# Attention of a Macaron block: half heads that share one set of keys and values

## The edit

Everything that a head does is now done by half heads of 512 queries, 64 units in all, and the fixed lists of fills give way to a fixed place within the 8 steps of a unit.

- The keys are no longer mapped for each head. The map of the queries and that of the keys are multiplied once (`attn_weights`, within the first mixture), so that a head's queries are mapped by the product and all heads use the common keys. Terms of the key bias that shift a whole row are computed for all heads ahead of attention (`shifts`).
- The values are no longer mapped for each head. Attention sums the common values, and the map of the values is multiplied into the output weights (`out_weights`, after the first mixture). The product of the high part of the probabilities with the values, one matmul of 129 columns before, is now two of 65 and 64.
- A maximum is taken over 1024 scores in one instruction, from a PSUM tile of two banks, and written as 16 bits. Three small matmuls per unit transpose, negate and shift the four columns of maxima; ACT copies the 4 x 128 result to SBUF and a DMA of the SyncE queue writes it as one row into the second operand of the scores (`max_row`).
- DVE divides the sums straight from PSUM; the copy by ACT and the addition by POOL are gone.
- Ahead of attention, 8 common products of queries and keys replace 12 with values, the values get 48 products of 64 columns, the fourth layer norm tile is normalised by DVE rather than POOL, and two and a half units are prepared before the first head starts.

```diff
--- before.py
+++ after.py
...
-        bank = [ctx.enter_context(nc.psum_tensor(f"bank{i}", [P, 512], F32))[:, :] for i in range(6)]
-        duo = ctx.enter_context(nc.psum_tensor("duo", [P, 2, 512], F32))
-        bank += [duo[:, 0, :], duo[:, 1, :]]
+        bank = [ctx.enter_context(nc.psum_tensor(f"bank{i}", [P, 512], F32))[:, :] for i in range(4)]
+        duo = [ctx.enter_context(nc.psum_tensor(f"duo{i}", [P, 2 * 512], F32))[:, :] for i in range(2)]
...
-        PV_AT = [[-7], [-6, -5], [-4], [-3, -2, -1], [], [0], [], [], [1], [2, 3], [4], [], [5], [6], [], [7, 8]]
-        ACC_STEP, ADD_STEP, NORM_STEP = (4, 5, 13)
-        DVE_SPLITS = (10, 13, 15)
-        QK = [f for f, (kind, _) in enumerate(FILLS) if kind in "qk"]
+        UNITS = HALVES * NH
+        TILE_AT, QUERY_AT = (0, 1, 3, 6), 2
+        ASIDE = (4, 7, 10, 13, 16, 19)
+        LAG, NORM_STEP = 5, 7
+        QHI_STEP, QLO_STEP = 3, 4
+        DVE_SPLITS = (2, 10, 13)
...
-            return bank[i if i < 6 else (i - 6) % 5]
-        def extra(i):
-            return bank[5 + i % 3]
+            return bank[i % 4]
+        def extra(c, k):
+            return duo[(c + k) % 2]
...
+            def max_row(u):
+                h, c = divmod(u, HALVES)
+                sp.wait_ge(maxrows_ready, u + 1)
+                sp.dma_start(q2[h % 2][DK:DK + 1, c * TGW:(c + 1) * TGW], maxrows[c][:, :]).then_inc(mrow_in, 16)
...
+            def query_high(u_, h, c, i, b):
+                hq, iq, half = (h + 1, 1 - i, 1) if c == 0 else (h + 2, i, 0)
+                if there(u_ + 1):
+                    act.wait_ge(maxrows_done, u_ + 2)
+                    wait(act, mrow_in, 16 * u_)
+                    act.activation(maxrows[1 - c][:, :], extra(c, 2)[0:TPG, TGW:TGW + P], ACT.Copy).then_inc(maxrows_ready, 1)
+                if there(u_ + 3):
+                    if half == 0:
+                        hx = column(act, hq, b[3])
+                        wait(act, q_lo, HALVES * (hq - 1))
+                        act.activation(hbias[iq][:, :], qbias[:, ds(hx, 1)], ACT.Copy).then_inc(hbias_ready, 1)
+                        act.wait_ge(hbias_ready, hq + 1)
+                    act.wait_ge(q_done, u_ + 4)
+                    act.activation(q1[iq][:, half * TGW:(half + 1) * TGW], extra(c, 2)[:, 0:TGW], ACT.Identity,
+                                   bias=hbias[iq][:, 0:1]).then_inc(q_hi, 1)
...
+            def attn_weights(c):
+                if c == 0:
+                    pe.wait_ge(attn_in, 16 * ATTN_DMAS)
+                if c < 3:
+                    wait(pe, turned_read, c)
+                    for k in range(PAIRS):
+                        last = pe.transpose(bank[7][:, k * DK:(k + 1) * DK], fqkv_32[:, c, k * P:(k + 1) * P],
+                                            ident[0:DK, 0:DK])
+                    last.then_inc(turned_done, 1)
+                elif c < 5:
+                    if c == 3:
+                        pe.wait_ge(turned_read, 3)
+                    else:
+                        pe.wait_ge(gl_split, 1)
+                    r = slice((c - 3) * DK, (c - 2) * DK)
+                    for k in range(PAIRS):
+                        last = pe.matmul(bank[7][:, k * DK:(k + 1) * DK], of_head(0, 2 * k + c - 3), turned[1][r, k, 0, :],
+                                         start=(k == 0), stop=True, skip_group_check=True)
+                    last.then_inc(g_done, 1)
...
+            def out_weights(n):
+                if n == 0:
+                    pe.wait_ge(obias_in, 32)
+                    pe.wait_ge(small_read, 4)
+                wait(pe, fo_low, n - 1)
+                for m in range(4):
+                    h = n // 2 + 2 * (n % 2 * 4 + m)
+                    r = slice(h % 2 * DK, h % 2 * DK + DK)
+                    last = pe.matmul(bank[7 - n % 2 * 2][:, m * P:(m + 1) * P], of_head(2, h),
+                                     fo_32[r, h // 2 * D:(h // 2 + 1) * D], start=(m == 0), stop=True,
+                                     skip_group_check=True)
+                last.then_inc(w_done, 1)
...
+            def v_product(b):
+                for j in range(JB):
+                    t = slice((b * JB + j) * P, (b * JB + j + 1) * P)
+                    mm3(bank[4 + b][:, j * DK:(j + 1) * DK], xh[:, t], xl[:, t], pwh[:, 2, 0, :], pwl[:, 2, 0, :],
+                        start=(j == 0), inc=v_done if j == JB - 1 else None)
...
+            def shifts(b):
+                pe.wait_ge(ul_ready, 4 * b + 3)
+                if b == 0:
+                    pe.wait_ge(small_read, 4)
+                for j in range(JB):
+                    t = slice((b * JB + j) * P, (b * JB + j + 1) * P)
+                    dst = bank[6 + b][:, j * H:(j + 1) * H]
+                    pe.matmul(dst, u[0][:, t], shift_h[:, :], start=(j == 0), stop=False, skip_group_check=True)
+                    last = pe.matmul(dst, u[0][:, t], shift_l[:, :], start=False, stop=True, skip_group_check=True)
+                last.then_inc(shift_done, 1)
...
+            def query(u_, h, c, i, b):
+                hq, half, bq = (h + 1, 1, b[2]) if c == 0 else (h + 2, 0, b[3])
+                dst = extra(c, 2)
+                if there(u_ + 1) or there(u_ + 3):
+                    wait(pe, smax_red, upto(TPG * UNITS, TPG * (u_ + 2) + 1))
+                if there(u_ + 1):
+                    hr, br = (h, b[1]) if c == 0 else (h + 1, b[2])
+                    hx = column(pe, hr, br)
+                    moved = shift[:, br, :, :].rearrange("p h j -> p (h j)")[:, ds(hx * JB + (1 - c) * TPG, TPG)]
+                    row = dst[0:TPG, TGW:TGW + P]
+                    pe.wait_ge(smax_red, TPG * (u_ + 2))
+                    pe.matmul(row, moved, ident16[:, :], start=True, stop=False)
+                    pe.matmul(row, tilemax[1 - c][:, :], minus_ident16[:, :], start=False, stop=False)
+                    pe.matmul(row, moved, minus_ident16[:, :], start=False, stop=True).then_inc(maxrows_done, 1)
+                if there(u_ + 3):
+                    hx = column(pe, hq, bq)
+                    gh_, gl_ = (m[:, ds(hx * P, P)] for m in (g_h, g_l))
+                    uu = u[0][:, bq * SEQ + half * TGW:bq * SEQ + (half + 1) * TGW]
+                    pe.matmul(dst[:, 0:TGW], gh_, uu, start=True, stop=False)
+                    pe.matmul(dst[:, 0:TGW], gl_, uu, start=False, stop=True).then_inc(q_done, 1)
...
+            def tile_scores(u_, h, c, i, b, n):
+                if not there(u_ + 2):
+                    return
+                k = n + n // 2
+                dst = extra(c, k)
+                if n == 0:
+                    wait(pe, smax_red, TPG * (u_ + 1) + 3)
+                    pe.wait_ge(q_hi, u_ + 3)
+                elif n == 1:
+                    wait(pe, smax_red, TPG * (u_ + 1) + 4)
+                elif n == 2:
+                    wait(pe, smax_red, TPG * (u_ + 2) + 2)
                else:
+                    wait(pe, q_lo, upto(UNITS, u_ + 4))
+                    wait(pe, maxrows_ready, u_ + 2)
+                for half in range(HALVES):
+                    kk = u[1][:, b[2] * SEQ + half * TGW:b[2] * SEQ + (half + 1) * TGW]
+                    last = pe.matmul(dst[:, half * TGW:(half + 1) * TGW],
+                                     q1[1 - i][:, (c * TPG + n) * P:(c * TPG + n + 1) * P], kk, start=True, stop=True)
+                last.then_inc(smax_done, 1)
...
+            def scores(h, i, b, s):
+                c, j = divmod(s, JB)
+                if j == 0:
+                    pe.wait_ge(q_lo, HALVES * h + c + 1)
+                    pe.wait_ge(mrow_in, 16 * (HALVES * h + c + 1))
                 wait(pe, exp_done, STEPS * h + s - 1)
+                k, t = slice(b * SEQ + j * P, b * SEQ + (j + 1) * P), slice(c * TGW, (c + 1) * TGW)
+                pe.matmul(bank[2 + s % 2][:, :], u[1][:, k], q1[i][:, t], start=True, stop=False)
+                pe.matmul(bank[2 + s % 2][:, :], keys_h[:, k], q2[i][:, t], start=False, stop=True).then_inc(st_done, 1)
+            def values(h, b, s):
+                c, j = divmod(s, JB)
...
                 pe.wait_ge(*split_count(h, s))
                 hi = prob[s % RING].bitcast(BF16).rearrange("p (n t) -> p n t", t=2)[:, :, 1]
                 for t in range(TPG):
-                    blk = half * TPG + t
-                    dst = bank[blk // 3][:, blk % 3 * VW:(blk % 3 + 1) * VW]
-                    c = slice(t * P, (t + 1) * P)
-                    pe.matmul(dst, hi[:, c], vv[i][:, j, 0:VW], start=(j == 0 and blk % 3 == 0), stop=False,
+                    dst = bank[c][:, t * AW:(t + 1) * AW]
+                    r = slice(t * P, (t + 1) * P)
+                    pe.matmul(dst, hi[:, r], vv[b][:, j, 0:AW], start=(j == 0 and t == 0), stop=False,
                               skip_group_check=True)
-                    last = pe.matmul(dst[:, 0:DK + 1], plow[s % RING][:, c], vv[i][:, j, 0:DK + 1], start=False,
```

(168 more changed lines are left out.)

513 lines of the change are left out of this document (204 added, 309 removed).

## What the kernel has to compute

```python
def attn(z, wq, wk, wv, fcq_w, fcq_b, fck_w, fck_b, fcv_w, fcv_b, fco_w, fco_b):   # z: (2, 1024, 128)
    q = (z @ wq @ fcq_w + fcq_b).reshape(b, n, 16, 64)
    k = (z @ wk @ fck_w + fck_b).reshape(b, n, 16, 64)
    v = (z @ wv @ fcv_w + fcv_b).reshape(b, n, 16, 64)
    scores = einsum('bihd,bjhd->bhij', q, k) / 8
    out = einsum('bhij,bjhd->bihd', softmax(scores), v)
    return out.reshape(b, n, 1024) @ fco_w + fco_b

def ffn(x, gate_w, w1, b1, w2, b2):      # 8 experts, each token goes to its best two
    ...

x = x + 0.5 * ffn(layernorm(x), ...)
x = x + attn(layernorm(x), ...)
x = x + 0.5 * ffn(layernorm(x), ...)
```

## Where the time went without the edit

| | before |
|---|---|
| time, median of 3 | 1021.64 us |
| the profiled execution, its own time | 1024.12 us |
| its span in the profile | 1022.4 us |
| busy PE / DVE / ACT / POOL | 845.6 / 828.7 / 641.9 / 634.7 us |
| share of the chain that ended last: PE / DVE / waits named issue / POOL / ACT | 62 / 14 / 7 / 7 / 6 % |
| maxima of 512 scores on DVE | 512 instructions, 206.3 + 129.5 us |

### Its profile

How to read it: one execution, slowest core, us unless ns; L and a number is a source line. 1 busy time by engine, 2 the same in 40 slices (tenths; PEclk the granted TensorE clock), 3 DMA queues, 4 the chain that set the end, 5 groups by cost and what they waited for, 6 DMA issues and landing times.

```text
span 1022.4 us, 28246 instructions
## 1 busy us (share of the span) xinstructions
PE 845.6 (83%) x9985; PEld 589.7 (58%) x9985; DVE 828.7 (81%) x1523; ACT 641.9 (63%) x1232; POOL 634.7 (62%) x626
## 2 busy tenths in 40 slices
PE   1199963799999999999999999999999988269970
PEld 1188951256556556555655555555565687269970
DVE  6756585699999999999999999999999866625562
ACT  2276742677777777777777677678777753147640
POOL 4840625378778778777877767777786822470614
PEclk9999986899999999999999999999999998569995
DMA  9843211000000000000000000000000000043222
GB/s 255 217 125 88 74 46 26 0 2 2 2 0 1 0 0 0 0 0 1 1 2 1 0 0 0 0 0 0 0 0 1 2 2 2 29 120 102 72 71 56
DMA packets 50771, 33.15 MB, mean 32 GB/s; under 512 B 5096, under 2 KB 48256, under 8 KB 50704
## 3 DMA queue, kind: packets, MB, share of 16 engines
q1 hardware_dynamic: 46608, 23.83, 8.7%
q0 software_dynamic: 4096, 8.40, 2.9%
HBM read 17.79 MB, written 14.42 MB: 32 GB/s over the span
## 4 chain that ended last, share of the span: by engine, by line
PE 62%; DVE 14%; issue 7%; POOL 7%; ACT 6%; DMA 2%; ACTq 0%; POOLq 0%; DVEq 0%; SPq 0%
PE bank L990 8%; PE bank L991 8%; PE bank L1005 8%; PE duo L974 7%; PE bank L1007 4%; PE bank L974 3%; POOL sorted_in L447 3%; PE bank L741 3%; PE bank L743 3%; PE bank L742 3%; ACT work L670 3%; POOL heads L460 3%; PE bank L834 2%; DVE work L1384 2%; DVE work L1365 2%
## 5 line engine op out<-in xcount | busy, mean ns | idle before, releaser
L515 POOL TENSOR_TENSOR work<-work 128x512 f16<-128x512 f32 x221 | 239.2, 1095 | 127.4 <-ACT work L698 127.4
L1374 DVE TENSOR_REDUCE tilemax<-duo 128x1 f32<-128x512 f32 x320 | 206.3, 673 | 10.6 <-PE duo L974 10.6
L698 ACT ACTIVATE work<-bank 128x512 f32<-128x512 f32 x256 | 152.1, 594 | 97.7 <-PE bank L991 96.1
L990 PE MATMUL bank<-work 128*128 128x512 f16 x512 | 194.7, 380 | 15.8 <-DVE work L1384 14.7
L991 PE MATMUL bank<-work 128*128 128x512 f16 x512 | 194.0, 379 | 0.0
L460 POOL DMA_INDIRECT heads<-sorted_out,slot x64 | 65.3, 1021 | 124.5 <-DMA sorted_out<-work 106.3
L1374 DVE TENSOR_REDUCE tilemax<-bank 128x1 f32<-128x512 f32 x192 | 129.5, 674 | 1.6 <-PE bank L974 0.6
L974 PE MATMUL duo<-work 128*128 128x512 f16 x320 | 122.2, 382 | 1.7 <-DVE work L1361 1.7
L515 POOL TENSOR_TENSOR plow<-xl 128x512 f16<-128x512 f32 x95 | 107.1, 1142 | 19.0 <-ACT xl L698 19.0
L1005 PE MATMUL bank<-work 128*128 128x129 f16 x1024 | 114.4, 220 | 0.4 <-ACT acc_sb L687 0.4
L1262 DVE TENSOR_TENSOR work<-work 128x512 f16<-128x512 f32 x92 | 63.3, 691 | 60.6 <-ACT work L593 59.2
(11 more groups left out here) (229 smaller groups left out, 2438.3 us busy)
## 6 DMA issues: line engine op xcount, KB each, us to landing
heads<-sorted_in SPq DMA_DIRECT2D x44, 128.0 KB, 3.0
sorted_out<-work SPq DMA_DIRECT2D x44, 128.0 KB, 1.8
heads<-ffn_w SPq DMA_DIRECT2D x8, 512.0 KB, 7.3
sorted_in<-work SPq DMA_DIRECT2D x24, 128.0 KB, 2.1
x<-attn_z SPq DMA_DIRECT2D x4, 256.0 KB, 4.3
sorted_in<-heads,slot POOLq DMA_INDIRECT x64, 2.2
heads<-sorted_out,slot POOLq DMA_INDIRECT x64, 2.5
y<-x SPq DMA_DIRECT2D x4, 256.0 KB, 2.4
```

The costliest lines, as they stand in the source:

```text
L515: pool.tensor_tensor(plow[s % RING], prob[s % RING], hi, ALU.subtract).then_inc(plow_pool, 1)
L698: act.activation(prob[s % RING], bank[3 + s % 2][:, :], ACT.Exp, scale=SCALE).then_inc(exp_done, 1)
L990: pe.matmul(bank[3 + s % 2][:, :], k1[i][:, c], q1[i][:, t], start=True, stop=False)
L1374: dve.tensor_reduce(tilemax[i][:, n:n + 1], extra(f)[:, :], AX.X, ALU.max).then_inc(smax_red, 1)
```

## Timing with the edit

Change in run time: -4.6%.

The kernel after takes 974.31 us (median of 4 runs, 973.82 to 975.42) against 1021.40 us before in the same session: a ratio of 0.9537, 95% interval 0.952 to 0.9553, or 47.1 us less.

A forecast was written before the change was run, and what follows sets the result against it. Attention, with PE and DVE both 96% busy before, was taken to be bound by PE alone after. 1021.6 - 54 (32 heads, 1.7 us each) + 8 of new work = 976 us, 8 times in 10 between 958 and 1004.

The forecast's parts named there:

- a head at 17.8 us: Attention: a head falls from 19.5 us to 17.8, 1.7 us saved 32 times, 54 us.
- the 8 us: Keys' and values' maps in the first mixture, output weights after it, fourth layer norm tile on DVE, serial attention start: cost some 8 us.
- PE alone limits after the change: Attention: after the change only PE limits, with 17.2 us of work per head.
- DVE no longer limits: Attention: DVE falls from 18.7 us per head to near 14 and stops limiting.
- near 14 us per head: DVE in attention: from 18.7 us, less maxima's fixed costs, some low parts and the masked product of 1.08 us.
- The split of 129 value columns into 65 and 64: Value products on PE in attention: the two parts cost the same as the one matmul of 129 columns.
- the 17.2 of the sum: PE's work per head in attention: 18.2 us, less 0.86 for keys and 16 small matmuls, plus 0.35 for six small ones.
- the 0.6 us that the sum left for waits: Attention: some waits where a unit's maxima, queries and row follow one another, taking a head from 17.2 to 17.8 us.
- The feared chain of maxima, transposition, copy, DMA and next scores: Attention: chain overruns a unit's 8 steps, each of 64 units waits 1.7 us; head 20.6 us, about 1065 us; slower 0.05.
- The 1.3 us of waits in the old kernel: Attention before: a head takes 19.5 us for 18.2 us of PE work, so some 1.3 us are waits.
- eight fixed costs of the maxima: DVE in attention: eight fixed costs of maxima go, an estimated 1.0 us per head.

## Looking back

### Why the prediction was right

976 us were predicted and 974.3 measured. The prediction put a head at 17.8 us after the change, and it took 17.71; it put some 8 us of new work ahead of attention, and attention starts 8.0 us later. The mechanism was right, but that the terms came out so closely is in part luck: within the head two errors cancel, and the 8 us were worked out from no row.

The main cause of the 47.1 us: a head of attention takes 1.79 us less, 32 times, 57.1 us in all, because PE now runs through it almost without a gap and with less work. By the starts of the matmuls, some 0.76 us per head (24 us) is work that PE no longer has, the keys' and values' products above all, and some 1.03 us per head (33 us) is time in which PE waited for ACT and DVE and no longer does. The work ahead of attention takes 8.0 us back. The two profiled executions differ by 49.8 us, the medians by 47.1.

- "PE alone limits after the change" was shown: with the queries' product computed twice, four matmuls of 512 columns more per head, the time rose by 28.0 us to 1002.3, against 27.5 us of added columns.
- "DVE no longer limits" holds as long as DVE's load is low. With extra maxima that filled DVE again (94% of attention), the kernel after took 1034.9 us, more than the kernel before. These maxima also hold the tiles of scores longer, which the run does not tell apart from the load. DVE was put near 14 us per head and shows 14.4 (81% of the 17.83 us that a head takes in the middle of attention); this too is partly luck, since the low parts of the probabilities, which the sum left as they were, fell from 3.6 to 2.4 us per head.
- The split of 129 value columns into 65 and 64 costs 0.0923 us for three products against 0.0870 for the two: 0.34 us per head, where nothing was counted. PE's work is 17.45 us and not the 17.2 of the sum; the 0.6 us that the sum left for waits covered it (0.26 are). The Trainium skill, page "VectorE: DVE Perf Modes", section "The TRN2 errata", gives a matmul max(60, 6 + columns) cycles at 2.4 GHz, an estimate of 0.216 us for 512 columns, 0.030 for 65 and 0.029 for 64; the trace agrees for the first two, 0.216 and 0.029, while the products of 64 columns stand 0.034 ahead of the next.
- The feared chain of maxima, transposition, copy, DMA and next scores fits into a unit: the trace names no wait of PE for the row of maxima on its way by DMA, and the weight loads of 22.5 heads waited 2.9 us for DVE in all. What is left are two holes of 0.1 us around the three small products of each row, whose cause stays open.
- The 8 us were listed as weight maps in the first mixture, output weights behind it, a layer norm tile on DVE and a serial start. No row stood behind the sum and the split wasn't given; that it came out is luck as far as the prediction shows. 7.6 of the 8.0 us are in the first mixture, where the last expert product starts at 146.4 instead of 138.8 us behind the 32-bit products of the weight maps. The rest cancels out.

One account was too simple, without harm to the sum. The 1.3 us of waits in the old kernel stood as something that DVE's relief would take away. In the old order it doesn't: maxima over half of the columns, some 4 us less for DVE per head, gave 13 us of the 47; 1.1 us less PE work gave 16; both gave 22. Either of the two took away the same wait: in the kernel before, every second head waited some 1.1 us more than the others, for DVE's masked row of maxima at its end (heads of 19.0 and 20.2 us in turn), and with either relief the heads are nearly equal; the waits on high and low parts of queries and keys stayed or grew. Shared keys and values in the old order gave 36 us, by the sums all of it PE's work (1.2 us per head) with the waits at 1.3 us as before; the short maxima on top gave 46 us in all, and still PE waited 1.06 us per head, on exponentials, high parts of queries and the masked row of maxima at a head's start. That run is as fast as the kernel after (973.3 us), but with 0.46 us less work per head and none ahead of attention. Only in the new order, with fixed places for the preparing work two units ahead, and with DVE's lower load, are the waits 0.26 us. Neither the order nor the lower loads gave that alone. Which part of the new order does it (half heads, the row by DMA, the division from PSUM, the earlier preparation) was not separated.

One term was mis-sized: eight fixed costs of the maxima were put at 1.0 us per head. In the trace a maximum over 512 starts 0.60 us after the one before it and one over 1024 1.13 us, so that a pair saves 0.07 and a head some 0.55 us. DVE has slack after the change, so this cost nothing.

### What to carry to other kernels

Cost a matmul by the distance of starts in a full stream and not by its duration, add that up for a stage, and compare with the stage's period: the rest is what a better order can win, and the sum is what it can't go below. Where two engines are both nearly full, don't expect a relief of either one alone to come through, since the waits move; here 4 us from DVE returned 0.5 us and 1.1 us from PE returned 0.56. Look at several repetitions and not only at their mean: here every second head carried the one wait that both reliefs took away. Work that depends on the weights alone (maps multiplied together) is paid for once and saves in every head: here 8 us for 32 times some 0.8.

### What the runs showed of the hardware

The same DVE instruction, the low part of 128 x 512 probabilities with both inputs in SBUF, takes 0.68 to 1.53 us, while GpSimd runs the same operation for other tiles. Kernel before, 300 to 700 us (duration min/median/max in ns):

```profile
L1409 DVE TENSOR_TENSOR plow<-xl x21: 677/680/1531, 298.6 to 691.5; 128x512 f16<-128x512 f32 x21
L1409 DVE TENSOR_TENSOR work<-work x20: 1306/1346/1383, 313.5 to 685.3; 128x512 f16<-128x512 f32 x20
L1409 DVE TENSOR_TENSOR plow<-xh x20: 683/1528/1543, 317.1 to 690.1; 128x512 f16<-128x512 f32 x20
```

After, two of a head's three take 0.69 us and one 1.12:

```profile
L1478 DVE TENSOR_TENSOR work<-work x44: 691/693/694, 308.0 to 691.5; 128x512 f16<-128x512 f32 x44
L1478 DVE TENSOR_TENSOR plow<-xh x22: 1043/1121/1127, 311.6 to 686.2; 128x512 f16<-128x512 f32 x22
```

So the same three instructions of a head load DVE with about a microsecond less in the new order than in the old one. The Trainium skill, page "SBUF — State Buffer", section "SBUF: two separate sides", says that a DVE instruction with two SBUF inputs and a GpSimd instruction that reads SBUF take a shared pair of ports in turn, for a whole instruction. The durations agree with it, but no run here took GpSimd away, so the cause was not tested.
